# One routing pass for both sequences, a ring of 24 tiles, weight splits on VectorE

## The chip, the cores and the metric

The kernel runs on one Trainium2 chip, on 8 cores that share nothing: each core takes two of the 16 sequences and writes their two outputs. The engines of a core are TensorE (PE, matrix products; PEld is its loading of weights), VectorE (DVE), ScalarE (ACT), GpSimd (POOL) and SyncE (SP), which issues most transfers. The metric is the device time of the slowest core in microseconds (us). The profile was taken on the slowest core of one execution.

## The reference

A core has x of 2 sequences, 512 rows of 128 numbers each. With xn the normalised x, the result is x + attention(xn) + ffn(xn):

```
q, k, v = xn Wq' + bq, xn Wk' + bk, xn Wv' + bv     (16 heads of 8)
attention = softmax(causal(q k' / sqrt(8) + alibi)) v, then Wo, bo

scores = sigmoid(xn gate_w')                  (32 experts)
choice = scores + gate_bias; per row: the best 2 of 4 groups of 8 experts
         (a group's score is the sum of its two best), then the best 8 experts
weights = scores of these 8, divided by their sum, times 2.5
ffn = sum over the experts of weight * down_e(silu(gate_e xn) * up_e xn) + a shared expert
```

The kernel evaluates all 32 experts for every row and multiplies each by its weight, which is zero outside the best 8.

## The kernel before, in words

**Units.** Two experts (64 wide each) make a unit of 128; the shared expert is one more. A sequence has 17 units (`UNITS`), the core 34 (`ALL_UNITS`), and a loop over `STEPS` runs one unit a step: k = 0 to 33. In step k TensorE projects unit k: three passes for the gate and three for the up half (`project_unit`, L931 to L933 in `three_passes`; the operands are split into a rounded part and a remainder, so a product takes hi·hi, hi·lo, lo·hi). ScalarE applies silu to the gate half (`gate`, L463) into a tile of the ring `hidden`, and VectorE multiplies the up half into the same tile (`hide`, L733). Gate and up each have two banks, so the gate half of unit k waits for `gate` of unit k-2 and its up half for `hide` of unit k-2. GpSimd then multiplies the tile by the experts' weights (`weigh`, L384; not for the shared unit) and TensorE multiplies it by the down matrix and adds it up (`down`, L998).

**Lag.** `schedule()` says which units are weighed in step k: none up to step `LAG`, then two a step until it has caught up. A down runs `DOWN_LAG` = 3 units behind. The ring has `HIDDEN_RING` tiles; silu of unit k waits for the down of unit k - `HIDDEN_RING`. What is left after step 33 is done in a tail, in which the first products of the attention are strewn (`MAXIMA_BEFORE`, `SCORES_BEFORE`).

**Weights of the projections** come in five chunks (`W_CHUNKS`: units 0-1, 2-4, 5-8, 9-12, 13-16, used by both sequences). ScalarE rounds each (`round_w`, L442 and L443, in the steps `ROUND_W_AT`), GpSimd takes the remainder (`split_w`, L374), and TensorE waits for it before the chunk's first unit.

**Routing.** TensorE makes the logits of a sequence (`logits`), ScalarE a tanh (L452), and VectorE works out the weights in 12 pieces (`score_experts` to `weigh_experts`, L660 to L727), once per sequence, strewn over the steps by the table `ROUTING_AT`: sequence 0 in steps 0 to 8, sequence 1 in steps 12 to 20. VectorE is strictly in order: a step is `hide(k)`, then the pieces of step k. The result is transposed (L952), copied out by ScalarE (L456), written to memory (L325) and read back by SyncE, spread over the partitions, in 16 chunks of two units (`spread_weights`, L308, two transfers each) into a ring of 4 chunks. Chunk c is fetched when chunk c-4 has been weighed.

**Second sequence and attention inputs.** Sequence 1 is normalised on VectorE in steps 8 and 9 (`variance`, `normalise`, L630 to L644, with a power on GpSimd, L367), transposed in step 11. k and q of a sequence are projected in the steps `QK_AT`, rounded by ScalarE (`round_qk`, L503, L505), split by GpSimd (`split_qk`, L389), and copied into rows by SyncE (`fill_rows`, L318). ScalarE's second `round_qk` waits for GpSimd's first `split_qk`. VectorE and ScalarE set heads apart (L755, L485) in steps 21 to 33.

After the tail a loop over 8 groups of 4 heads does the attention (scores, exponentials, products; TensorE busy throughout).

Of the kernel before, what the change touches and what calls it, by code (L numbers as in the profile page):

```python
# [44 lines left out]
LAG, END_LAG = 15, 2  # L45
HIDDEN_RING = 17
# [48 lines left out]
def program(nc, dram):  # L95
    with ExitStack() as outer:
# [21 lines left out]

        passing = held("passing", [P, S])
# [14 lines left out]
        weights = hidden[:, 0:TILES * PER, :].rearrange("p (n j) s -> p n j s", n=TILES)  # L134


        with ExitStack() as inner:
# [13 lines left out]
            TG = TILES * N_GROUP  # L151
# [5 lines left out]
            group_score = early("group_score", [P, TILES, N_GROUP])  # L157
            beats = [early(f"beats{d}", [P, TILES, N_GROUP + d]) for d in (1, 2, 3)]
            net = [early(f"net{d}", [P, TILES, N_GROUP]) for d in (1, 2, 3)]
            group_on = early("group_on", [P, TILES, N_GROUP])  # L160
            top8 = early("top8", [P, TILES, TOP_K])
            w_sum = early("w_sum", [P, TILES])
# [36 lines left out]
        wt_out, spread_in = [sem(f"wt_out{b}") for b in range(B)], [sem(f"spread_in{n}") for n in range(SPREAD_RING)]  # L199
# [20 lines left out]

        LAST_ROUND = ALL_UNITS - HIDDEN_RING
# [6 lines left out]
        K_APART_AT, MAXIMA_AT, MAX_TURN_AT, Q_APART_AT = ((21, 22, 22, 22), (25, 29, 33, 31)), (23, 24, 25, 27, 28), 30, (31, 31, 30, 31)  # L228
# [7 lines left out]
        early = [(-1, 0, ("xt", 0)), (XT1, 0, ("xt", 1))] + [(k, 1, ("logits", b)) for b, k in enumerate(LOGITS)] + [(k, 2, ("wt", b)) for b, k in enumerate(SPREAD_AT)]  # L236
        MISC = [use for _, _, use in sorted(early)] + [("ffn", 0), ("max", 0)]
# [43 lines left out]
        def _(sp):  # L281
# [17 lines left out]
            def spread_weights(c):  # L299
# [5 lines left out]
                assert k >= SPREAD_AT[b]  # L305
# [15 lines left out]
            for k, weighing in STEPS:  # L321
                if k in SPREAD_AT:
                    b = SPREAD_AT.index(k)
                    sp.wait_ge(misc_free, MISC_FREE["wt", b])
                    sp.dma_start(dram["wt"][b].rearrange("e (t p) -> t e p", t=TILES), wt[:, b, :]).then_inc(wt_out[b], 16)  # L325
                    sp.wait_ge(wt_out[b], 16)
                    if b == 0:

                        sp.wait_ge(w_split, 2 * len(W_CHUNKS))
                        for sent in range(SPREAD_RING):  # L330
                            spread_weights(sent)
                        sent = SPREAD_RING
# [26 lines left out]
        def _(pool):  # L359
# [9 lines left out]
            def split_w(c):  # L369

                at = slice(W_CHUNKS[c][0] * P, W_CHUNKS[c][1] * P)
                for n, (raw_w, hi, lo) in enumerate(((wg_raw, wg_hi, wg_lo), (wu_raw, wu_hi, wu_lo))):
                    pool.wait_ge(w_rounded, 2 * c + n + 1)
                    pool.tensor_tensor(lo[:, at], raw_w[:, at], hi[:, at].bitcast(F32), ALU.subtract).then_inc(w_split, 1)  # L374
# [938 lines left out]
```

## Time and profile before

| | us |
|---|---|
| median of 3 runs (range) | 196.3 (195.97 to 198.66) |
| the profiled execution | 197.44 |
| its span on the slowest core, core 6 | 195.7 |
| busy in the span: PE / DVE / ACT / POOL | 178.0 / 127.5 / 103.8 / 102.6 |

The profiled execution takes 1.74 us more than its span, and is 1.1 us above the median. Rows of the timeline give start, duration, engine, line, operation and operands in us from the span's start; a bracket holds the idle time of that engine just before and what ended it. A row with xN merges N instructions. The chain of waits is the chain of work that ended last, followed back from the end.

### The profile page before, as it was taken

To read this page: it belongs to the slowest core of one execution; us is meant where nothing else is said; L and a number is where in the kernel's file an instruction comes from. 1 tells how busy PE (TensorE), PEld (TensorE's weight loads), DVE (VectorE), ACT (ScalarE), POOL (GpSimd) and SP (SyncE) were. 2 spreads that over 40 slices of the span, in tenths; PEclk is the share of its full clock that TensorE was granted. 3 is DMA by queue.
4 is the path that set the end of the run, shared out by engine and by line. 5 is a ranking of instruction groups with operands and counts; after the bars stand their busy time and mean duration, and the time that the engine had idled before them with its cause. 6 is when DMAs were issued, how large, how long until landed. Compare 5 with 4: busy or idle time off the path is not lost.

```text
span 195.7 us, 2720 instructions; the slowest of 8 cores (190.9 to 195.7 us)
## 1 busy us (share of the span) xinstructions
PE 178.0 (91%) x872; PEld 110.6 (57%) x872; DVE 127.5 (65%) x270; ACT 103.8 (53%) x203; POOL 102.6 (52%) x110
## 2 busy tenths in 40 slices
PE   5698099996999997999999999999999999998993
PEld 2285077684666654666766664737464647463542
DVE  2349967989561448354557558888888887885202
ACT  2378215455211531231264547787878786787960
POOL 3647700206992499995255931849493938422100
PEclk9969859999999999999999999999999999999999
DMA  5999300059999929887000000303031201000001
GB/s 120 245 288 268 93 0 2 11 125 221 229 174 240 201 68 223 210 203 169 0 0 0 3 0 0 82 9 75 14 66 25 60 0 54 5 0 0 0 3 54
DMA packets 11750, 17.32 MB, mean 89 GB/s; under 512 B 1976, under 2 KB 5432, under 8 KB 11576
## 3 DMA queue, kind: packets, MB, share of 16 engines
q1 hardware_dynamic: 11688, 16.63, 36.6%
q0 software_dynamic: 48, 0.52, 1.0%
q8 instruction: 7, 0.11, 0.3%
q14 instruction: 7, 0.06, 0.1%
HBM read 13.35 MB, written 0.66 MB: 72 GB/s over the span
## 4 chain that ended last, share of the span: by engine, by line
PE 66%; DVE 18%; ACT 7%; issue 4%; DMA 2%; POOL 1%; POOLq 0%; SPq 0%; DVEq 0%; ACTq 0%
PE sums_ps L998 14%; PE score_pair L1048 9%; PE sums_ps L1075 6%; PE quad L931 6%; PE quad L933 6%; PE quad L932 6%; DVE gate_up L755 5%; PE quad L1027 5%; ACT hidden L554 3%; ACT kq_rows L477 3%; PE quad L1016 3%; PE misc_ps L927 2%; DMA const<-in_const 2%; DVE hidden L733 2%; PE score_pair L1027 1%
## 5 line engine op out<-in xcount | busy, mean ns | idle before, releaser
L554 ACT ACTIVATE hidden<-score_pair 128x512 f32<-128x512 f32 x76 | 43.7, 598 | 16.7 <-PE score_pair L1048 14.9
L463 ACT ACTIVATE hidden<-quad 128x512 f32<-128x512 f32 x34 | 20.4, 599 | 53.1 <-PE quad L933 53.0
L384 POOL TENSOR_TENSOR hidden<-hidden,raw 128x512 f32<-128x512 f32 x32 | 41.0, 1304 | 12.7 <-DVE hidden L733 10.6
L733 DVE TENSOR_TENSOR hidden<-quad,hidden 128x512 f32<-128x512 f32 x34 | 23.3, 690 | 29.3 <-PE quad L933 26.7
L931 PE MATMUL quad<-xt_hi,gate_up 128*128 128x512 f32 x66 | 34.7, 525 | 7.4 <-DVE hidden L733 7.4
L778 DVE TENSOR_REDUCE parts<-quad 128x4 f32<-128x1024 f32 x28 | 33.9, 1223 | 6.9 <-PE quad L1027 6.6
L427 POOL TENSOR_SCALAR_AFFINE_SELECT hidden<-hidden 128x512 f32<-128x512 f32 x28 | 17.8, 636 | 32.3 <-ACT hidden L554 32.3
L998 PE MATMUL sums_ps<-hidden,wd 128*128 128x512 f32 x68 | 32.8, 592 | 0.0
L1048 PE MATMUL score_pair<-gate_up,kq_rows 120*128 120x512 f32 (+1 forms) x76 | 32.0, 453 | 0.5 <-ACT hidden L554 0.2
L932 PE MATMUL quad<-xt_hi,gate_up 128*128 128x512 f32 x66 | 27.1, 411 | 0.0
L933 PE MATMUL quad<-xt_lo,gate_up 128*128 128x512 f32 x66 | 27.1, 411 | 0.0
L410 POOL TENSOR_TENSOR gate_up<-kq_rows,const 128x512 fp32r<-128x512 f32 x24 | 24.5, 1041 | 0.0
L1027 PE MATMUL quad<-gate_up,kq_rows 120*128 120x512 f32 x70 | 23.9, 408 | 0.1
L1075 PE MATMUL sums_ps<-hidden,values 128*32 128x256 f32 (+3 forms) x240 | 21.4, 436 | 0.7 <-ACT hidden L554 0.4
L931 PEld LDWEIGHTS quad<-xt_hi,gate_up 128*128 128x128 f32 x66 | 13.2, 199 | 14.9 <-DVE hidden L733 8.7
L1048 PEld LDWEIGHTS score_pair<-gate_up,kq_rows 120*128 120x128 f32 (+1 forms) x76 | 13.9, 190 | 13.6 <-ACT hidden L554 6.8
L755 DVE TENSOR_SCALAR gate_up<-kq_rows,const 128x512 fp32r<-128x512 f32 x29 | 16.6, 626 | 3.0 <-ACT kq_rows L477 2.5
L998 PEld LDWEIGHTS sums_ps<-hidden,wd 128*128 128x128 f32 x68 | 12.5, 189 | 7.5 <-issue 5.0
L932 PEld LDWEIGHTS quad<-xt_hi,gate_up 128*128 128x128 f32 x66 | 13.2, 200 | 6.2 <-issue 4.1
L1027 PEld LDWEIGHTS quad<-gate_up,kq_rows 120*128 120x128 f32 x70 | 13.2, 190 | 3.3 <-issue 1.0
L933 PEld LDWEIGHTS quad<-xt_lo,gate_up 128*128 128x128 f32 x66 | 13.0, 197 | 3.2
L374 POOL TENSOR_TENSOR gate_up<-raw,gate_up 128x512 fp32r<-128x512 f32 (+2 forms) x10 | 10.9, 1108 | 5.0 <-ACT gate_up L442 5.0
(138 smaller groups left out, 204.7 us busy)
## 6 DMA issues: line engine op xcount, KB each, us to landing
raw<-wt_rows SPq DMA_DIRECT2D x32, 256.0 KB, 4.6
kq_rows<-kq_split SPq DMA_DIRECT2D x24, 128.0 KB, 2.9
wd<-in_wd SPq DMA_DIRECT2D x1, 1088.0 KB, 13.0
raw<-in_wg SPq DMA_DIRECT2D x3, 256.0 KB, 6.2
raw<-in_wu SPq DMA_DIRECT2D x3, 256.0 KB, 8.1
x_rows<-in_x SPq DMA_DIRECT2D x2, 256.0 KB, 4.1
kq_rows<-in_fixed POOLq DMA_DIRECT2D x1, 512.0 KB, 10.3
out<-result SPq DMA_DIRECT2D x1, 256.0 KB, 2.3
```

Of the source, the lines that this page charges most:

```text
L384: pool.tensor_tensor(slot, slot, spread[:, c % SPREAD_RING, r % CHUNK, :], ALU.mult).then_inc(weighted, 1)
L554: act.activation(weights[:, kb, :, qb * P:(qb + 1) * P], bank("score", n, p).rearrange("p (j q) -> p j q", j=PER), ACT.Exp).then_inc(score ...
L733: V.tensor_tensor(slot, up_ps[k % 2], slot, ALU.mult).then_inc(hidden_full, 1)
L755: V.tensor_scalar(out[n % 2][:, j, :], rows[n % GROUPS].bitcast(F32), const[:, own + j:own + j + 1], None, ALU.mult).then_inc(done, 1)
L778: V.tensor_reduce(out[:, (4, 5, 3, None, 2)[r], :], ps.rearrange("p i (j k) -> p j i k", j=PER), AX.XY, ALU.max, negate=True).then_inc(don ...
L931: pe.matmul(out, lhs[0], rhs[0], start=True, stop=False)
L932: pe.matmul(out, lhs[1], rhs[0], start=False, stop=False)
L933: return pe.matmul(out, lhs[0], rhs[1], start=False, stop=True)
L998: pe.matmul(ffn_ps[:, :], wd[:, tile(u)], hidden[:, k % HIDDEN_RING, :], start=u == 0, stop=u == UNITS - 1).then_inc(summed, 1)
L1027: last = pe.matmul(out.rearrange("p (j k) -> p j k", j=PER), q_rows[g][0:ROWS, tile(qb)], k_apart[n % 2][0:ROWS, :, tile(kb)], start=True, ...
L1048: last = pe.matmul(out.rearrange("p (j q) -> p j q", j=PER), k_rows[n % GROUPS][rows, tile(kb)], q_apart[n % 2][rows, :, tile(qb)], start= ...
L1075: last = pe.matmul(out[32 * j:32 * j + 32, (first - start) * P:(end - start) * P], values[:, b, at:at + 32], weights[:, kb, j, first * P:e ...
```

## The change

- Routing runs once for both sequences, on tiles of twice the width, in 13 pieces in steps 7 to 17 (`match_replace` of the second four tiles is a piece of its own). One transpose pair, one copy, one pair of writes; the spread transfers for both sequences start in step 19 instead of 10 and 21.
- `LAG` 15 becomes 22 and the ring 17 becomes 24: no unit is weighed before step 23's list, the first down is in step 24 (before: step 17), and 15 downs remain for the tail (before: 6). `weights` of the attention lie in other tiles of the ring.
- `split_w` moves from GpSimd to VectorE: chunk 0 and 1 before the loop, the others after `hide` of steps 0, 2 and 4. `round_w` of the last three chunks is in steps 1, 2, 4 (before 1, 3, 4).
- The second sequence's `variance` runs on VectorE before the loop, its normalisation on GpSimd; its transposes are in step 3 (before 11), its logits in step 5 (before 12).
- k and q of sequence 0 are projected in steps 9 and 10 (before 12 and 13), values in 12 and 14 (before 17 and 18), and SyncE's copies into rows come ahead of the spread transfers. GpSimd's load of the fixed rows is behind the second normalisation.
- GpSimd waits once for the first group's maxima (`FIRST_MAXIMA_AT`), before weighing unit 18.
- ScalarE calls silu once on a single column ahead of its first rounding, and exp once behind step 33.

```diff
-LAG, END_LAG = 15, 2
-HIDDEN_RING = 17
+LAG, END_LAG = 22, 2
+HIDDEN_RING = 24
...
-        weights = hidden[:, 0:TILES * PER, :].rearrange("p (n j) s -> p n j s", n=TILES)
+        weights = [hidden[:, HIDDEN_RING - (n + 1) * PER:HIDDEN_RING - n * PER, :] for n in range(TILES)]
...
-            TG = TILES * N_GROUP
+            TG = ALL_TILES * N_GROUP
...
-        XT1, LOGITS, SPREAD_AT = 11, (0, 12), (10, 21)
-
-        ROUND_W_AT, ROUND_ATTENTION_AT = (1, 3, 4), 7
-        SPLIT_ATTENTION_AT, QK_AT, VALUES_AT, ROWS_AT = 10, ((12, 13), (19, 21)), (17, 18), (12, 13, 15, 18)
...
-        MAXIMA_BEFORE, SCORES_BEFORE, EXPONENTIALS_BEFORE = (1, 2), (1, 4), (2, 2)
-
-        NORMALISE_AT = (8, 9, 11)
-        ROUTING_AT = ((0, 0, 1, 1, 3, 3, 4, 5, 6, 6, 7, 8), (12, 12, 12, 12, 12, 12, 12, 13, 13, 17, 19, 20))
+        XT1, LOGITS, SPREAD_AT = 3, (0, 5), 19
+
+        ROUND_W_AT, ROUND_ATTENTION_AT = (1, 2, 4), 6
+        SPLIT_ATTENTION_AT, QK_AT, VALUES_AT, ROWS_AT = 7, ((9, 10), (19, 20)), (12, 14), (11, 12, 13, 14)
...
+        FIRST_MAXIMA_AT = 32
+        MAXIMA_BEFORE, SCORES_BEFORE, EXPONENTIALS_BEFORE = (1, 3), (6, 9), (2, 2)
+
+        NORMALISE_AT = 4
+        SPLIT_W_AT = (0, 2, 4)
+        ROUTING_AT = (7, 8, 9, 10, 11, 12, 13, 14, 15, 16, 16, 17, 17)
...
+                if k == SPREAD_AT:
+                    sp.wait_ge(misc_free, MISC_FREE["wt", 0])
+                    for b in range(B):
+                        sp.dma_start(dram["wt"][b].rearrange("e (t p) -> t e p", t=TILES), wt[:, b, :]).then_inc(wt_out, 16)
+                    sp.wait_ge(wt_out, B * 16)
...
+            def normalise_second():
+                pool.wait_ge(misc_full, MISC_READY["xt", 0])
+                pool.wait_ge(has_rstd, 2)
+                for i in range(TILES):
+                    pool.tensor_scalar(xn[:, i, :], x_rows[:, TILES + i, :], mean_var[:, i, 0:1], rstd[:, i:i + 1], ALU.subtract, ALU.mult).then_inc(has_xn, 1)
...
             inverse_deviation(0)
-            split_w(0)
+            inverse_deviation(1)
+            normalise_second()
 
             pool.dma_start(kq_rows[R_MAX:, :, :, :], dram["fixed"]).then_inc(fixed_in, 16)
-            for c in range(1, len(W_CHUNKS)):
-                split_w(c)
-            inverse_deviation(1)
             for k, weighing in STEPS:
+                if k == FIRST_MAXIMA_AT:
+                    pool.wait_ge(max_split, 1)
...
+            act.wait_ge(zeroed, 1)
+            act.activation(warm[:, 0:1], values[:, 0, 0:1], ACT.Silu)
...
+            act.activation(warm[:, 1:2], values[:, 0, 1:2], ACT.Exp)
...
-                        act.wait_ge(summed, LAST_ROUND + (kb + 1) * PER)
+                        act.wait_ge(summed, HIDDEN_RING - kb * PER)
...
+            def split_w(c):
+                at = slice(W_CHUNKS[c][0] * P, W_CHUNKS[c][1] * P)
+                for n, (raw_w, hi, lo) in enumerate(((wg_raw, wg_hi, wg_lo), (wu_raw, wu_hi, wu_lo))):
+                    dve.wait_ge(w_rounded, 2 * c + n + 1)
+                    V.tensor_tensor(lo[:, at], raw_w[:, at], hi[:, at].bitcast(F32), ALU.subtract).then_inc(w_split, 1)
...
-            def score_experts(b):
-                dve.wait_ge(misc_free, MISC_FREE["logits", b])
...
+            def score_experts():
+                dve.wait_ge(misc_free, MISC_FREE["logits", B - 1])
                 dve.wait_ge(small_in, 32)
-                then(V.tensor_scalar(th[:, of(b), :], th[:, of(b), :], 0.5, 0.5, ALU.mult, ALU.add))
-                then(V.tensor_tensor(choice[:, of(b), :], th[:, of(b), :], over_tiles(gate_b[:, :], E), ALU.add))
...
+                then(V.tensor_scalar(th[:, :, :], th[:, :, :], 0.5, 0.5, ALU.mult, ALU.add))
+                then(V.tensor_tensor(choice[:, :, :], th[:, :, :], over_tiles(gate_b[:, :], E), ALU.add))
...
             normalise(0)
+            split_w(0)
             split_inputs(0)
...
+            split_w(1)
+            variance(1)
...
+            def transpose_weights():
+                pe.wait_ge(has_w_row, 1)
+                take_misc("wt", 0)
+                for b in range(B):
+                    last = pe.transpose(misc_ps[:, b * P:(b + 1) * P], w_row[:, of(b), :].rearrange("p t e -> p (t e)"), ident)
+                last.then_inc(misc_full, 1)
```

The order on VectorE from the first normalisation (L644, L647 after) on, `hide` being L733 and L747, `split_w` L653, `variance` L630 and L633, after. Before:

```order
L644 TENSOR_SCALAR passing<-x_rows,mean_var,rstd 128x128 x4
L648 TENSOR_TENSOR xt_lo<-xt_raw,xt_hi 128x512
L733 TENSOR_TENSOR hidden<-quad,hidden 128x512
L660 TENSOR_SCALAR th<-th 128x128
L661 TENSOR_TENSOR choice<-th,gate_b 128x128
L665 TENSOR_TENSOR hi1<-choice 128x64
L666 TENSOR_TENSOR lo1<-choice 128x64
L733 TENSOR_TENSOR hidden<-quad,hidden 128x512
L669 TENSOR_TENSOR hi2<-hi1 128x32
L670 TENSOR_TENSOR lo2a<-hi1 128x32
L671 TENSOR_TENSOR lo2b<-lo1 128x32
L672 TENSOR_TENSOR lo2<-lo2a,lo2b 128x32
```

On VectorE at the same place now (`variance` keeps L633 and L636 there):

```order
L647 TENSOR_SCALAR passing<-x_rows,mean_var,rstd 128x128 x4
L653 TENSOR_TENSOR gate_up<-raw,gate_up 128x256 x2
L657 TENSOR_TENSOR xt_lo<-xt_raw,xt_hi 128x512
L653 TENSOR_TENSOR gate_up<-raw,gate_up 128x384 x2
L633 BN_STATS stats<-x_rows 128x6 x4
L636 BN_AGGR mean_var<-stats 128x2 x4
L638 TENSOR_SCALAR var_eps<-mean_var 128x4
L747 TENSOR_TENSOR hidden<-quad,hidden 128x512
L653 TENSOR_TENSOR gate_up<-raw,gate_up 128x512 x2
L747 TENSOR_TENSOR hidden<-quad,hidden 128x512 x2
L653 TENSOR_TENSOR gate_up<-raw,gate_up 128x512 x2
L747 TENSOR_TENSOR hidden<-quad,hidden 128x512 x2
```

The routing of sequence 0 left the first steps, and ten splits and the second variance took its place; the routing now stands behind `hide` of step 7.

GpSimd from the inverse deviation (L367) to the first weighing (L384) before:

```order
L367 TENSOR_TENSOR rstd<-var_eps,const 128x4
L374 TENSOR_TENSOR gate_up<-raw,gate_up 128x256 x2
L395 DMA kq_rows<-in_fixed 32x4096
L374 TENSOR_TENSOR gate_up<-raw,gate_up 128x384 x2
L374 TENSOR_TENSOR gate_up<-raw,gate_up 128x512 x6
L367 TENSOR_TENSOR rstd<-var_eps,const 128x4
L389 TENSOR_TENSOR kq_split<-passing,kq_split 128x512 x2
L384 TENSOR_TENSOR hidden<-hidden,raw 128x512 x9
```

GpSimd over the same part of the program now (L373 is the second normalisation, L388 `split_qk`, L383 `weigh`):

```order
L367 TENSOR_TENSOR rstd<-var_eps,const 128x4 x2
L373 TENSOR_SCALAR passing<-x_rows,mean_var,rstd 128x128 x4
L395 DMA kq_rows<-in_fixed 32x4096
L388 TENSOR_TENSOR kq_split<-passing,kq_split 128x512 x4
L383 TENSOR_TENSOR hidden<-hidden,raw 128x512 x32
```

The ten splits are gone from GpSimd, all four splits of k and q stand ahead of the first weighing, and the 32 weighings follow each other.

SyncE's transfers behind the last parameter before (L325 writes the routing's result, L308 spreads it, L318 fills rows):

```order
L325 DMA wt_rows<-wt 4x32x128
L308 DMA raw<-wt_rows 64x2x512 x8
L318 DMA kq_rows<-kq_split 32x1024
L318 DMA kq_rows<-kq_split 32x2x512 x2
L318 DMA kq_rows<-kq_split 32x1024
L318 DMA kq_rows<-kq_split 32x2x512 x2
```

SyncE's transfers at the same place now (L326, L309, L319):

```order
L319 DMA kq_rows<-kq_split 32x1024
L319 DMA kq_rows<-kq_split 32x2x512 x2
L319 DMA kq_rows<-kq_split 32x1024
L319 DMA kq_rows<-kq_split 32x2x512 x2
L326 DMA wt_rows<-wt 4x32x128 x2
L309 DMA raw<-wt_rows 64x2x512 x32
```

The rows of sequence 0 are filled first, and all 32 spread transfers stand in one run.

## Rows read from the trace of the kernel before

**Rows 1.** Head of the page.

```profile
span 195.7 us, 2720 instructions; the slowest of 8 cores (190.9 to 195.7 us)
```

**Rows 2.** PE's waits on core 6: total us, times, longest.

```profile
PE quad L931 <- DVE hidden L733: 7.4, 3, 5.6
PE score_pair L1027 <- DVE gate_up L755: 1.4, 1, 1.4
```

**Rows 3.** Unit 1 to last down, core 6: length, busy by engine, clock, DMA.

```profile
13.42:114.29 100.87, 91.75 (x339) 62.22 (x339) 65.16 (x159) 37.64 (x69) 59.16 (x48) 0.97 0.54 123
```

**Rows 4.** Timeline of core 6, steps 1 to 5.

```profile
15.81 1.16 DVE L669 TENSOR_TENSOR hi<-hi 128x32 f32<-128x32 f32 x1
...
18.43 4.95 POOL L374 TENSOR_TENSOR gate_up<-raw,gate_up 128x512 fp32r<-128x512 f32 x4 [0.27 <-ACT gate_up L442]
...
23.45 1.29 DVE L733 TENSOR_TENSOR hidden<-quad,hidden 128x512 f32<-128x512 f32 x2
...
24.20 0.79 PE L931 MATMUL quad<-xt_hi,gate_up 128*128 128x512 f32 x1 [5.58 <-DVE hidden L733]
```

**Rows 5.** Two stretches on every core (columns as in 3): cores 0, 2, 6.

```profile
18.50:24.20 5.70, 3.63 (x15) 2.29 (x13) 5.43 (x18) 2.43 (x5) 2.77 (x3) 1.00 0.78 203
...
18.50:24.20 5.70, 3.98 (x11) 2.60 (x10) 5.49 (x17) 1.73 (x3) 3.15 (x4) 0.54 0.77 204
...
24.20:29.90 5.70, 5.70 (x13) 4.45 (x14) 3.82 (x18) 0.78 (x2) 0.00 (x0) 0.50 0.00 0
```

**Rows 6.** Timeline of core 6, routing of sequence 1 in steps 12 and 13.

```profile
41.43 0.23 DVE L660 TENSOR_SCALAR th<-th 128x128 f32<-128x128 f32 x1 [0.21 <-ACT th L452]
...
44.51 1.30 POOL L389 TENSOR_TENSOR kq_split<-passing,kq_split 128x512 fp32r<-128x512 f32 x1 [7.64 <-ACT kq_split L505]
44.62 1.23 DVE L693 TENSOR_TENSOR net<-net 128x16 f32<-128x16 f32 x1
...
46.88 0.69 DVE L733 TENSOR_TENSOR hidden<-quad,hidden 128x512 f32<-128x512 f32 x1
```

**Rows 7.** Groups by line and form: busy us, mean ns of one, idle before.

```profile
L648 DVE TENSOR_TENSOR xt_lo<-xt_raw,xt_hi 128x512 fp32r<-128x512 f32 x2 | 1.4, 692 | 1.7 <-ACT xt_raw L448 1.5
L661 DVE TENSOR_TENSOR choice<-th,gate_b 128x128 f32<-128x128 f32 x2 | 0.6, 293 | 0.1
L665 DVE TENSOR_TENSOR hi<-choice 128x64 f32<-128x64 f32 x2 | 0.4, 224 | 0.1
L705 DVE MAX8 top<-in_groups 128x8 f32<-128x32 f32 x8 | 0.9, 180 | 0.0
L384 POOL TENSOR_TENSOR hidden<-hidden,raw 128x512 f32<-128x512 f32 x32 | 41.0, 1304 | 12.7 <-DVE hidden L733 10.6 <-DMA raw<-wt_rows 2.2
```

**Rows 8.** Timeline of core 6: starts of two units and two pairs of downs.

```profile
30.46 0.40 PE L931 MATMUL quad<-xt_hi,gate_up 128*128 128x512 f32 x1
...
31.86 0.40 PE L931 MATMUL quad<-xt_hi,gate_up 128*128 128x512 f32 x1
...
61.28 1.88 PE L998 MATMUL sums_ps<-hidden,wd 128*128 128x512 f32 x4
...
64.40 1.88 PE L998 MATMUL sums_ps<-hidden,wd 128*128 128x512 f32 x4
```

**Rows 9.** Timeline: ScalarE's second rounding, behind GpSimd.

```profile
45.84 0.69 ACT L503 ACTIVATE passing<-score_pair,bq 128x512 f32<-128x512 f32 x1 [0.55 <-POOL kq_split L389]
```

**Rows 10.** SyncE: the write, the spreads' issues, and their landing.

```profile
37.28 0.70 SPq L325 DMA_DIRECT2D wt_rows<-wt  x1
...
39.87 5.22 SPq L308 DMA_DIRECT2D raw<-wt_rows  x8
...
DMA to landing us min/median/max: 3.7/4.6/8.0
```

**Rows 11.** VectorE sets heads apart, in step 22 and in the attention.

```profile
72.25 3.59 DVE L755 TENSOR_SCALAR gate_up<-kq_rows,const 128x512 fp32r<-128x512 f32 x3
...
121.18 1.28 DVE L755 TENSOR_SCALAR gate_up<-kq_rows,const 128x512 fp32r<-128x512 f32 x3
```

More of the change, by code:

```diff
@@ L703, in best_experts, with take_experts @@
-            def best_experts(b):
-                for i in range(TILES):
-                    last = V.max(top8[:, i, :], in_groups[:, b * TILES + i, :])
+                then(V.tensor_tensor(grp(in_groups), grp(choice), on, ALU.mult))
+                then(V.tensor_scalar(in_groups[:, :, :], in_groups[:, :, :], 0.0, None, ALU.add))
+            def best_experts():
+                for i in range(ALL_TILES):
+                    last = V.max(top8[:, i, :], in_groups[:, i, :])
                 then(last)
-            def take_experts(b):
+            def take_experts():
@@ L719, in sum_weights, with take_more_experts, mark_experts @@
-            def sum_weights(b):
-                rows = taken[:, of(b), :]
+            def take_more_experts():
+                for i in range(TILES, ALL_TILES):
+                    last = V.match_replace(taken[:, i, :], top8[:, i, :], in_groups[:, i, :], NEVER)
+                then(last)
+            def mark_experts():
+                rows = taken[:, :, :]
+                then(V.tensor_tensor(rows, rows, in_groups[:, :, :], ALU.not_equal))
+                then(V.tensor_tensor(rows, rows, th[:, :, :], ALU.mult))
@@ L837, in _ @@
             normalise(0)
+            split_w(0)
             split_inputs(0)
-            pieces = (score_experts, pair_off, pair_winners, group_scores, compare_groups, net_wins, mask_groups, best_experts, take_experts, mark_experts, sum_weights, weigh_experts)
-            beside = [(SPLIT_ATTENTION_AT, split_attention, None)] + list(zip(NORMALISE_AT, (variance, normalise, split_inputs), (1, 1, 1)))
-            beside += [(k, piece, b) for b in range(B) for k, piece in zip(ROUTING_AT[b], pieces)]
+            split_w(1)
+            variance(1)
+            pieces = (score_experts, pair_off, pair_winners, group_scores, compare_groups, net_wins, mask_groups, best_experts, take_experts, take_more_experts, mark_experts, sum_weights, weigh_experts)
+            beside = [(SPLIT_ATTENTION_AT, split_attention, None)] + [(NORMALISE_AT, split_inputs, 1)] + [(at, split_w, 2 + c) for c, at in enumerate(SPLIT_W_AT)]
+            routing = list(zip(ROUTING_AT, pieces))
             for k, weighing in STEPS:
@@ L858, in _ @@
                         piece(b)
+                for at, piece in routing:
+                    if at == k:
+                        piece()
                 for j in range(PER):
@@ L1074, in multiply @@
                         at = (kb * HEADS + g * PER + j) * (DH + 1)
-                        last = pe.matmul(out[32 * j:32 * j + 32, (first - start) * P:(end - start) * P], values[:, b, at:at + 32], weights[:, kb, j, first * P:end * P],
+                        last = pe.matmul(out[32 * j:32 * j + 32, (first - start) * P:(end - start) * P], values[:, b, at:at + 32], weights[kb][:, j, first * P:end * P],
                                          start=kb == 0, stop=kb == end - 1)
@@ L1135, in _ @@
                     logits(LOGITS.index(k))
-                if k in SPREAD_AT:
-                    transpose_weights(SPREAD_AT.index(k))
+                if k == SPREAD_AT:
+                    transpose_weights()
                 for b in range(B):
```

94 lines of the change are left out of this document (37 added, 57 removed).

## The prediction

> **What bounds the kernel now.** I read the head of the page first, then the waits of TensorE, then the stretch with the units, then the timeline where TensorE stood. The cores end between 190.9 and 195.7 us although they do the same work [rows 1], so part of the time is lost to something that differs from core to core. On core 6 TensorE waited 7.4 us in three places for `hide` on VectorE, 5.6 of them at once, and 1.4 us for a head set apart on VectorE [rows 2]. From unit 1 to the last down it is busy for 91.75 of 100.87 us [rows 3]: 9.12 us are idle, and 8.8 of them are these two lines. So this stretch is TensorE's own work plus waits for VectorE; what can be won is the waits and what they do to the clock.
>
> The timeline shows where the long one comes from [rows 4]. In steps 1 to 3 VectorE does the small steps of the routing of sequence 0, tiles of 16 or 32 columns. They take 1.16 us each while GpSimd subtracts 128x512 tiles (`split_w`, four in 4.95 us); the 128x64 form of the same operation takes 0.224 us [rows 7]. `hide` of two units stands behind them and starts at 23.45; TensorE comes back at 24.20 after 5.58 us, and from 24.20 to 29.90 its granted clock is 0.50, its lower level of 1.2 GHz [rows 5]. 5.70 us at half the clock carry 2.85 us of work. On core 0 the same stretch kept 1.00, on core 2 it fell with waits of another pattern [rows 5]; that is the difference between the cores.
>
> That GpSimd is the cause shows a second time [rows 6]. In step 12 the routing of sequence 1 runs with GpSimd idle and each small step is short, until `split_qk` starts on GpSimd at 44.51: the next step of 16 columns takes 1.23 us. The Trainium skill (SBUF — State Buffer, section "SBUF: two separate sides") says that a VectorE operation with two SBUF inputs and a GpSimd operation that reads SBUF exclude each other for the whole instruction. The trace agrees: 1.23 us beside a GpSimd instruction of 1.30.
>
> **The change, part by part.**
>
> *Splits to VectorE.* GpSimd's ten subtractions go, and with them the 5.58 us, the 2.85 us behind it and the slow routing steps. VectorE gets ten subtractions; the 128x512 form costs 0.692 us there [rows 7]. Chunk 0 (two of 128x256, half of that each) lies between the first normalisation and the first product, which waits for ScalarE's copy anyway. Chunk 1 and the second variance stand before `hide` of unit 0, which was waiting for silu: I charge 0.5 us, between 0 and about 1.5. Chunk 2 holds `hide` of unit 1 until ScalarE has rounded it; TensorE may run two units of 1.40 us [rows 8] ahead, which hides nearly all: 0.5 us, between 0 and 1.4 (two subtractions). Chunks 3 and 4 are two steps apart and have spare time. A GpSimd instruction that overlaps here is the second normalisation; it is bounded by one `split_w` (about 1.24 us for 128x512, rows 4) for each of its four quarter-size instructions, and TensorE needs the result only in step 3.
>
> By the Trainium skill (SBUF — State Buffer, section "SBUF: two separate sides") the moved subtractions have two SBUF inputs and would themselves wait for the normalisation on GpSimd. At 1.24 us for each of the two splits in step 0 the sum would come out 2.5 us higher, if nothing covered it.
>
> *One routing pass.* Seven of the twelve pieces took 41.43 to 46.88 us, 5.45, of which 1.0 is the collision [rows 6]: 4.4 us. The other five are, by the rows' sizes, 8 operations like MAX8 (0.18), three of 128 columns (0.29) and five smaller ones (0.22) [rows 7]: an estimate of 3.3 us. So a pass costs 7.7 us for four tiles, 15.4 for both. Twice the width costs less than twice: from 64 to 128 columns an operation goes from 0.224 to 0.293 us [rows 7], so to 256 it adds about 0.14. Eight such operations, 1.1; the eight per-tile ones double, 1.4; the small ones 0.6: 10.8 us, an estimate, between 7.7 and 15.4.
>
> In steps 7 to 17 VectorE then has 11 `hide` of 0.65 (two in 1.29, rows 4), 7.1; the routing, 10.8; two moves of values, 1.4; the split of the attention weights, 0.6: 19.9 us. TensorE has 11 units of 1.40, k and q at half a unit each, and values at about a down each (0.86, half of 3.12 less 1.40, rows 8): 18.5 us. VectorE is later by 1.4 us. ScalarE's second rounding of k and q waits for GpSimd by 0.55 us [rows 9] and delays a silu and its `hide`: 0.6. Both end in TensorE's wait for the transposed weights in step 19: 2.0 us, between 0 and 6 (routing at 15.4). The 1.57 us of the same kind that stand in the 7.4 before are gone with the old places.
>
> *Later spread, longer lag.* From the transposed weights to the first weighed unit: transpose and copy 0.7 (estimate); the two writes, 0.65 for the second issue and 2.6 from issue to the first spread (39.87 less 37.28), 3.2; two spread issues of 0.65 and a landing of 4.6 behind the second, 5.3; one weighing of 1.3 [rows 7, 10]: 10.5 us. TensorE meanwhile has k and q of sequence 1 (1.4), units 20 to 24 (7.0), down 0 (0.9) and the first maxima (0.5): 9.8. A wait of 0.7 us; with the landing at 3.7 none, at 8.0 it is 4.1. Afterwards GpSimd needs 2.6 us for two units and TensorE 3.12 for a step [rows 8]. The 32 weighings take 41.7 us; TensorE, from down 1 on, nine steps of 3.12, a tail of 15 downs and some 5 us of maxima and scores, 46. So GpSimd is done 4 us early: that is the cover for `FIRST_MAXIMA_AT`, which I cost at nothing. In the old order GpSimd idled 10.6 us waiting for `hide` and 2.2 for a landing in this part [rows 7]; the transfers kept up.
>
> *k and q sooner, rows first on SyncE.* TensorE's work is the same. SyncE's 12 row copies now stand ahead of the spread; k and q are done in step 11, eight steps before the spread, so nobody waits. The set-apart heads of step 22 took 3.59 us for three beside weighing and take 1.28 in the attention [rows 11]. The weighing now begins after step 22, so the 1.4 us of TensorE go; one `split_qk` may still meet them (1.3).
>
> *Table loads, ring, tail.* The early silu and exp take a load each off ScalarE where TensorE had work: nothing. Ring 24 needs the down of unit k-24, which stands at most in the same step: nothing. The tail's 15 downs replace others in the loop: nothing.
>
> **The sum.** Removed: 9.12 and 2.85, 12.0 us. New: 0.5, 0.5, 2.0, 0.7, 3.7 us. Net 8.3 us. The profiled execution took 197.44, its span 195.7 and 1.74 around it: 189.1. It lay 1.1 us above the median of the runs: **188.0 us**. Core 0, which had no low clock, would gain 2.85 less but ends 4.8 earlier, so it does not decide.
>
> **The rivals.**
>
> 1. *The weights come late.* VectorE's merged pass costs twice a single one (15.4), or the eight spread transfers, issued at once, land after 8.0 us: TensorE waits 4.6 or 3.4 us longer, 192.6 or 191.4 us; 191 to 194. For it: routing and spread are now one chain for both sequences, where before the second sequence's was hidden behind the first's downs. Against it: the rows' slope with width, and the median landing.
>
> 2. *It doesn't do what it says.* The pass meets GpSimd again (`split_qk` twice at 1.3 us, set-apart heads once), landings are late too, and TensorE stands for as long as before in new places: 194 to 198. Against it: GpSimd has no other work between its second normalisation and the first weighing.
>
> 3. *Nothing new waits.* All 12.0 us less 0 to 1: 184.4 to 185.5. It asks that every cover holds.
>
> 4. *Slower: the clock falls in the paced stretch.* From step 7 to 19 TensorE follows VectorE and stands a little in every unit. On core 2 TensorE, busy for 3.98 of 5.70 us, ran at 0.54 [rows 5]. If it fell so here, W us at the lower level would cost W/2, of which the 2.0 us of waiting are already paid. The 21 us of TensorE's work in these steps would take 42: 19 us more, 207. It ends slower than before from W = 21 us on. Against it: core 0 stood for 2.07 of the same 5.70 us and kept 1.00 [rows 5], and here TensorE is busy for nine tenths.
>
> **How the numbers follow.** The forecast, 185.5 to 191: 0.58. Rival 1: 0.20. Rival 2: 0.10. Rival 3: 0.07. Rival 4: 0.05. Two per cent, about what a measurement of this kernel tells from no change, is 3.9 us: faster means below 192.4. That is the forecast, rival 3 and about half of rival 1: 0.76. Within it: the other half and most of rival 2: 0.18. Slower by over 2%: 0.06. The range reaches from rival 3 to the far end of rival 1: 184.5 to 194.0; it leaves out rival 4 and most of rival 2.
>
> **What would show it.** Right: no wait of TensorE over 2 us before step 19, its clock at 1.00 from unit 1 on, small routing steps at about 0.2 us; the long wait for `hide` gone; one wait of 1 to 3 us for the transposed weights in step 19; one of at most 2 for the first weighing; the three set-apart heads of step 22 in about 1.3 us; GpSimd done weighing before the last downs. Wrong: routing steps still at 1.2 us without `split_qk` beside them, a wait of over 4 us for the weights or the first landing, TensorE waiting for GpSimd in the tail, or a clock of 0.5 in steps 7 to 19.

## The result, and the profile after

The changed kernel takes **190.94 us** (median of 4, 190.43 to 192.04) and the kernel before 196.13 us beside it (median of 4, 195.84 to 198.66). The ratio is 0.9734, 95% interval 0.9684 to 0.9784: faster by 2.7%. The forecast was 188.0 us, with a range of 184.5 to 194.0 and a chance of 0.76 for faster by over 2%. Ratios leave out executions in which one die ran longer at a lower clock or which took over 1.5% more than the kernel's fastest; medians and ranges hold every execution.

The profiled execution took 190.78 us. The head of its page, beside 195.7 in [rows 1]:

```profile
span 189.0 us, 2677 instructions; the slowest of 8 cores (186.4 to 189.0 us)
```

TensorE's waits on core 4, the slowest (line waited for, total us, times, longest):

```profile
PE misc_ps L959 <- POOL passing L373: 1.6, 2, 1.2
PE quad L951 <- DVE hidden L747: 1.3, 2, 1.0
PE sums_ps L1020 <- POOL hidden L383: 0.9, 1, 0.9
...
PE misc_ps L973 <- DVE w_row L741: 0.5, 1, 0.5
```

Against [rows 2]: the 7.4 us for `hide` are 1.3, the 1.4 for a set-apart head are gone. New is the first row: TensorE waits for the second normalisation, which now runs on GpSimd.

Unit 1 to the last down, then two stretches behind it (length, busy by engine PE, PEld, DVE, ACT, POOL, granted clock, DMA share, GB/s), to be read against [rows 3]:

```profile
11.33:107.62 96.29, 91.66 (x339) 61.10 (x339) 57.32 (x131) 38.90 (x72) 56.24 (x47) 0.98 0.52 136
107.62:111.27 3.65, 3.49 (x21) 2.31 (x23) 3.14 (x3) 1.97 (x4) 0.64 (x1) 1.00 0.00 0
111.27:189.00 77.73, 72.98 (x496) 40.43 (x496) 55.22 (x95) 58.35 (x122) 36.17 (x46) 1.00 0.11 28
```

The span is 6.70 us shorter. The stretch gives 4.58 of them (100.87 to 96.29): its idle time fell from 9.12 to 4.63. Unit 1 starts 2.09 us sooner (11.33 against 13.42). That is luck of the core, not the change: over the eight cores unit 1 starts at 11.29 to 13.45 us before and at 11.33 to 13.62 after, 12.5 in the mean both times. The rest of the program is as long as it was (81.4 us).

The start, timeline of core 4 (start, length, engine, line, operation; in brackets the wait ahead of it):

```profile
14.30 0.69 DVE L747 TENSOR_TENSOR hidden<-quad,hidden 128x512 f32<-128x512 f32 x1
...
15.05 0.50 PE L951 MATMUL quad<-xt_hi,gate_up 128*128 128x512 f32 x1 [1.03 <-DVE hidden L747]
15.69 4.28 POOL L373 TENSOR_SCALAR passing<-x_rows,mean_var,rstd 128x128 f32<-128x128 f32 x4 [0.19 <-POOL rstd L367]
...
17.31 1.28 DVE L653 TENSOR_TENSOR gate_up<-raw,gate_up 128x512 fp32r<-128x512 f32 x2
...
19.24 0.33 PE L959 MATMUL misc_ps<-const,passing 128*128 128x128 f32 x1 [1.19 <-POOL passing L373]
...
20.02 0.47 PE L959 MATMUL misc_ps<-const,passing 128*128 128x128 f32 x1 [0.45 <-POOL passing L373]
20.15 0.78 PE L951 MATMUL quad<-xt_hi,gate_up 128*128 128x512 f32 x1
```

The four instructions of the normalisation start at 15.69; the third and fourth transpose stand for them by 1.19 and 0.45, together 1.64 us. The second and the third of the four, shown by themselves:

```profile
16.88 0.79 POOL L373 TENSOR_SCALAR passing<-x_rows,mean_var,rstd 128x128 f32<-128x128 f32 x1
17.66 1.53 POOL L373 TENSOR_SCALAR passing<-x_rows,mean_var,rstd 128x128 f32<-128x128 f32 x1
```

The third starts while the two splits of step 2 run on VectorE, from 17.31 to 18.59, and ends 0.6 us behind them; the splits take 0.68 each, no longer than the same form in [rows 7]. Over the eight cores 16 of these instructions start with no split running and take 0.78 to 0.80 us, and 16 start beside one and take 1.19 to 1.83. So the splits that moved to VectorE hold the normalisation on GpSimd: without them four of 0.79 would end at 18.85, and TensorE would have stood for about half a us (an estimate from these rows).

What follows, cores 3 and 4 over 16 to 24 us (columns as above):

```profile
16.00:24.00 8.00, 6.02 (x30) 4.35 (x28) 5.14 (x9) 4.90 (x10) 5.03 (x5) 1.00 0.66 196
16.00:24.00 8.00, 6.22 (x22) 4.36 (x21) 4.11 (x8) 4.15 (x9) 4.65 (x5) 0.79 0.63 180
```

Core 3 stood for as long and kept its clock; core 4 fell to 0.79 in the mean, which costs 6.22 times 0.21, 1.3 us.

The routing and the step behind it, timeline of core 4:

```profile
33.83 0.18 DVE L684 TENSOR_TENSOR hi<-hi 128x32 f32<-128x32 f32 x1
...
34.38 1.31 POOL L388 TENSOR_TENSOR kq_split<-passing,kq_split 128x512 fp32r<-128x512 f32 x1 [13.74 <-ACT kq_split L504]
34.48 1.27 DVE L688 TENSOR_TENSOR group_score<-hi,lo 128x32 f32<-128x32 f32 x1
...
41.99 0.84 DVE L714 MAX8 top<-in_groups 128x8 f32<-128x32 f32 x8
...
49.32 0.44 PE L973 MATMUL misc_ps<-const,w_row 128*128 128x128 f32 x2 [0.48 <-DVE w_row L741]
```

Small steps take 0.2 us; one meets `split_qk` and takes 1.27. TensorE waits 0.48 us for the transposed weights.

First weighing and pause, the same timeline:

```profile
57.01 1.27 DVE L769 TENSOR_SCALAR gate_up<-kq_rows,const 128x512 fp32r<-128x512 f32 x3
...
59.10 7.42 POOL L383 TENSOR_TENSOR hidden<-hidden,raw 128x512 f32<-128x512 f32 x6 [1.92 <-DMA raw<-wt_rows]
...
79.72 20.56 POOL L383 TENSOR_TENSOR hidden<-hidden,raw 128x512 f32<-128x512 f32 x16 [0.32 <-DVE max_cols L809]
```

Three heads are set apart in 1.27 us instead of 3.59 [rows 11]. The pause costs GpSimd 0.32 us; it is done weighing at 100.28, 7.3 us ahead of the last down.

### The profile page after: what moved, and what is told of

Same layout as the page of the kernel before. It is cut to its first block, busy times and chain, and to the rows that moved or that the text cites. A ratio compares the mean times of both kernels' runs of the same rounds, so it can differ in the third digit from the quotient of the medians.

```text
span 189.0 us, 2677 instructions; the slowest of 8 cores (186.4 to 189.0 us)
## 1 busy us (share of the span) xinstructions
PE 176.6 (93%) x872; PEld 108.2 (57%) x872; DVE 119.6 (63%) x244; ACT 102.5 (54%) x203; POOL 95.8 (51%) x104
## 4 chain that ended last, share of the span: by engine, by line
PE 65%; DVE 8%; DMA 7%; ACT 7%; POOL 4%; issue 3%; SPq 3%; POOLq 0%; ACTq 0%; DVEq 0%
PE sums_ps L1020 15%; PE score_pair L1070 9%; PE sums_ps L1097 6%; PE quad L951 6%; PE quad L953 6%; PE quad L952 6%; PE quad L1049 5%; DMA raw<-in_wu 4%; ACT hidden L557 4%; DVE gate_up L769 3%; ACT kq_rows L476 3%; PE quad L1038 3%; DMA raw<-wt_rows 3%; PE misc_ps L947 2%; POOL passing L373 2%
## 5 line engine op out<-in xcount | busy, mean ns | idle before, releaser
L383 POOL TENSOR_TENSOR hidden<-hidden,raw 128x512 f32<-128x512 f32 x32 | 40.4, 1300 | 2.7 <-DMA raw<-wt_rows 2.3
L747 DVE TENSOR_TENSOR hidden<-quad,hidden 128x512 f32<-128x512 f32 x34 | 23.3, 689 | 24.5 <-PE quad L953 22.0
L1020 PE MATMUL sums_ps<-hidden,wd 128*128 128x512 f32 x68 | 32.2, 595 | 1.0 <-POOL hidden L383 0.9
L951 PE MATMUL quad<-xt_hi,gate_up 128*128 128x512 f32 x66 | 31.6, 478 | 1.5 <-DVE hidden L747 1.3
L953 PE MATMUL quad<-xt_lo,gate_up 128*128 128x512 f32 x66 | 26.5, 402 | 0.0
L952 PE MATMUL quad<-xt_hi,gate_up 128*128 128x512 f32 x66 | 26.5, 401 | 0.0
L388 POOL TENSOR_TENSOR kq_split<-passing,kq_split 128x512 fp32r<-128x512 f32 x4 | 5.2, 1306 | 31.3 <-ACT kq_split L504 31.3
L1020 PEld LDWEIGHTS sums_ps<-hidden,wd 128*128 128x128 f32 x68 | 12.5, 189 | 11.7 <-issue 7.4
L769 DVE TENSOR_SCALAR gate_up<-kq_rows,const 128x512 fp32r<-128x512 f32 x29 | 15.6, 589 | 3.0 <-ACT kq_rows L476 2.5
L951 PEld LDWEIGHTS quad<-xt_hi,gate_up 128*128 128x128 f32 x66 | 12.9, 196 | 7.8 <-DVE hidden L747 2.7
L952 PEld LDWEIGHTS quad<-xt_hi,gate_up 128*128 128x128 f32 x66 | 12.9, 195 | 4.6 <-issue 2.4
```

The costliest lines, as they stand in the source:

```text
L383: pool.tensor_tensor(slot, slot, spread[:, c % SPREAD_RING, r % CHUNK, :], ALU.mult).then_inc(weighted, 1)
L747: V.tensor_tensor(slot, up_ps[k % 2], slot, ALU.mult).then_inc(hidden_full, 1)
L951: pe.matmul(out, lhs[0], rhs[0], start=True, stop=False)
L952: pe.matmul(out, lhs[1], rhs[0], start=False, stop=False)
L953: return pe.matmul(out, lhs[0], rhs[1], start=False, stop=True)
L1020: pe.matmul(ffn_ps[:, :], wd[:, tile(u)], hidden[:, k % HIDDEN_RING, :], start=u == 0, stop=u == UNITS - 1).then_inc(summed, 1)
```

## The experiments

**The second normalisation.** Two kernels take its wait away in different ways: one puts it on VectorE, one leaves it on GpSimd and reads it two steps later.

```diff
-            normalise_second()
...
+    beside = [..., (1, normalise, 1)] + ...
```

> The changed kernel with one difference: the second normalisation runs on VectorE in step 1 instead of on GpSimd. Theory: GpSimd took 4.28 us for it, TensorE waited 1.64 us in the transposes of step 3 and then ran at half clock until 22.85; on VectorE it takes 1.1 us. Both waits and the low clock go, VectorE's 1.1 us costs at most 0.5: 188.0 to 189.0 us, the transposes start without a wait over 0.5. Rival: VectorE is the pace of steps 7 to 17 and the wait in step 3 is only taken over by later waits for hide and for the transposed weights: 190.5 to 191.5, with those waits longer by 1.5 to 3 us.

```diff
-        XT1, LOGITS, SPREAD_AT = 3, (0, 5), 19
+        XT1, LOGITS, SPREAD_AT = 5, (0, 6), 19
-        NORMALISE_AT = 4
+        NORMALISE_AT = 6
```

> The changed kernel with the second sequence's transposes in step 5 instead of 3, its logits and split in step 6; the normalisation stays on GpSimd. Theory: GpSimd is done at about 20.0 us, TensorE reaches the transposes at about 20.5, so the wait of 1.64 us and the low clock behind it are gone without any work moved: 188.0 to 189.0 us. Rival (as for the run before): 190.5 to 191.5. If this one is fast and the normalisation on VectorE is not, VectorE's time is what costs there.

On VectorE: 190.45 us (188.86 to 192.02), ratio 0.9606, interval 0.9512 to 0.9700, from the two executions at 188.9. In the other two, at 192.0, one or two cores ended at 189.2 to 190.3. On such a core (core 4 of the profiled execution) TensorE no longer stands for the transposes, but longer for the first weighing:

```profile
PE sums_ps L1019 <- POOL hidden L383: 2.5, 1, 2.5
```

So what the normalisation on VectorE is worth stays open. Read in step 5: 188.99 us (187.99 to 190.35), ratio 0.9615, 0.9540 to 0.9691. The timeline of the second kernel, GpSimd's normalisation and the transposes, which stand for nothing now:

```profile
15.71 4.28 POOL L373 TENSOR_SCALAR passing<-x_rows,mean_var,rstd 128x128 f32<-128x128 f32 x4 [0.19 <-POOL rstd L367]
...
20.48 0.60 PE L959 MATMUL misc_ps<-const,passing 128*128 128x128 f32 x4
```

The normalisation is as long as before, only its reader moved, and the kernel is 2.0 us faster than the changed one by the medians (2.7 in a second measurement below), of the 2.9 that waiting and clock cost. Its waits show where some of it went, to the first weighing (0.9 in the changed kernel):

```profile
PE sums_ps L1020 <- POOL hidden L383: 1.7, 1, 1.7
PE quad L951 <- DVE hidden L747: 1.2, 2, 0.9
```

**The splits.** The kernel before, with the ten subtractions on VectorE and nothing else changed (`split_w` behind the first normalisation and behind `hide` of steps 1, 3 and 4):

> The kernel before with one part of the change alone: the ten splits of the projection weights on VectorE (chunks 0 and 1 ahead of the loop, the others in steps 1, 3, 4), routing, ring and lag as before. Theory: the small routing steps of sequence 0 take about 0.2 instead of 1.2 us, the wait of 5.58 us shrinks; but routing (7.7 us) and six splits (4.1) now share VectorE in nine steps with hide (5.9), 17.7 us for 12.6 of TensorE, so some 3 us of waits for hide remain: 192 to 194.5 us. Rival A: the splits are the whole gain, 190.5 to 191.5. Rival B: they give nothing alone, since VectorE gets as late as it was, 195.5 to 197.

193.72 us (193.00 to 194.12), ratio 0.9858, 0.9781 to 0.9935. That is about half of the whole gain. Its waits:

```profile
PE quad L930 <- DVE hidden L729: 4.8, 5, 1.6
...
PE score_pair L1026 <- DVE gate_up L751: 1.6, 1, 1.6
```

The 5.58 us at once are gone, but VectorE still has the routing of sequence 0 among the first `hide`. The rest is left to the other parts of the change, the routing's new place among them; no run here separates these. The other half of the question is what makes a small step long, so the kernel before was also run with its splits left on GpSimd, but cut to 128 columns each:

```diff
+                    for u in range(*W_CHUNKS[c]):
+                        part = slice(u * P, (u + 1) * P)
+                        last = pool.tensor_tensor(lo[:, part], ...)
```

> The kernel before with GpSimd's splits cut into pieces of 128 columns (34 instructions instead of 10), nothing moved. Theory: a VectorE step with two inputs waits for the end of the GpSimd instruction that is running, so with pieces of about 0.35 to 0.45 us the small routing steps beside them take 0.3 to 0.6 us instead of 1.16 to 1.33, and the wait of 5.58 us in step 5 shrinks to 1 to 3: 192.5 to 194.5 us. Rival: the two engines share the bandwidth, or small steps are slow there for another reason; then they stay at 1.0 to 1.3 us, and with GpSimd no faster the kernel takes 195.5 to 198.

194.63 us (194.25 to 195.39), ratio 0.9907, 0.9879 to 0.9935. Timeline:

```profile
20.03 6.74 POOL L376 TENSOR_TENSOR gate_up<-raw,gate_up 128x128 fp32r<-128x128 f32 x16 [0.32 <-ACT gate_up L445]
20.15 0.37 DVE L682 TENSOR_TENSOR group_score<-hi,lo 128x16 f32<-128x16 f32 x1
```

GpSimd does the same columns, in pieces of 0.42 us (6.74 by 16), and the small steps that meet one take 0.37 to 0.50 us where they took 1.15 to 1.33: a step is held for one GpSimd instruction, not slowed by what GpSimd moves. TensorE's longest wait for `hide` fell from 5.58 to 1.6 us.

**The early table loads.** The two `warm` activations taken out:

> The changed kernel without the two early activations that load the tables of silu and exp. My theory: each load of 1.28 us returns to ScalarE, one ahead of the first silu, where TensorE already waits for the hide of unit 0 (1.03 us), the other ahead of the first exp, behind the last downs; TensorE waits up to 1.3 us more in each place if ScalarE is late there: 190.9 to 192.5 us. Rival, as the prediction had it: nothing changes at all, 190.5 to 191.3 us with the same waits.

192.63 us (191.47 to 192.86), ratio 0.9792, 0.9737 to 0.9846; the interval overlaps that of the changed kernel. Its loads on ScalarE's timeline:

```profile
11.96 1.28 ACT L462 ACT_TABLE_LOAD   x1
...
101.07 1.28 ACT L553 ACT_TABLE_LOAD   x1 [6.30 <-PE score_pair L1066]
```

The load at 11.96 stands directly ahead of the first silu, and a wait of TensorE of 0.72 us for ScalarE's silu, new, follows. Ahead of the second load ScalarE had been idle for 6.30 us, and no new wait follows it. The price of about 1 us is near what the spread allows to see; "no change at all" is the less likely reading.

**The lag.** First weighing two steps earlier:

```diff
-LAG, END_LAG = 22, 2
+LAG, END_LAG = 20, 2
```

> The changed kernel with the first weighed unit two steps earlier (LAG 20 in place of 22). My theory: the first weighing waits for a transfer (1.92 us) that starts at a fixed point, so TensorE loses most of two units' cover of 1.40 us each at the first down: its wait of 0.94 us becomes 2.5 to 3.8 us and the time 192.5 to 194 us, with three quarters or more of the wait in one place. Rival: TensorE's wait moves ahead but the two units that it no longer did early are done later in the shade of GpSimd's weighings, so the time stays at 190.5 to 191.5 us.

198.38 us (196.63 to 199.22), ratio 1.0082, 1.0046 to 1.0117: the whole gain is gone, and 0.8% more. The wait is where it was expected, and larger; its row, and windows of the slowest core:

```profile
PE sums_ps L1020 <- POOL hidden L383: 4.8, 2, 4.4
```

```profile
58.00:64.00 6.00, 2.07 (x2) 0.50 (x2) 1.22 (x4) 0.00 (x0) 3.75 (x4) 0.63 0.92 223
64.00:70.00 6.00, 5.98 (x16) 3.54 (x17) 0.69 (x1) 0.60 (x1) 6.00 (x5) 0.80 0.84 224
```

GpSimd waits 4.88 us for the first transfer, until 60.25, about as late as in the changed kernel (59.10), so the chain of transfers has its own time and TensorE has to have work until then. My theory had the wait and left out what follows it, a clock of 0.63 and 0.80 and one `split_qk` between the first two weighings.

**Variance and normalisation later on VectorE**, with the transposes in step 5:

```diff
+    beside = [..., (1, variance, 1), (3, normalise, 1)] + ...
```

> The changed kernel with the second variance and the second normalisation on VectorE behind the hides of units 1 and 3, and the second transposes in step 5. My theory: the wait for GpSimd's normalisation (1.64 us) and the low clock behind it (about 1.35 us) go, as in the kernel with the transposes in step 5 alone (188.99), and the variance no longer stands ahead of the hide of unit 0 (wait of 1.03 us to about 0.4): 188.0 to 189.2 us. Rival: the two pieces on VectorE, 1.1 us and about 1 us, delay the hides of units 2 to 4 and the chunks of splits behind them, TensorE waits there for 1 to 2 us in place of it, and the time is 189.5 to 191 us.

190.61 us (190.14 to 192.71), ratio 0.9725, 0.9634 to 0.9816: the time of the rival, but not by its cause. In the profiled execution seven cores end at 184.8 to 186.4 and core 7 at 189.1, by a wait of 2.1 us for the first normalisation, whose x landed at 5.12 there and at 4.26 on core 6. Windows of cores 6 and 7, from 13 to 20 us:

```profile
13.00:20.00 7.00, 6.22 (x25) 4.15 (x24) 6.28 (x20) 5.48 (x11) 1.68 (x2) 1.00 0.86 280
13.00:20.00 7.00, 7.00 (x25) 5.86 (x24) 4.03 (x11) 3.75 (x9) 0.00 (x0) 0.60 0.87 288
```

The edit does what it should where the clock holds, and one core of eight that loses 2.8 us at 0.60 in the start sets this execution's time. The time is the slowest core's, so a gain on seven cores is not seen.

**The pause.** I had costed it at nothing, and it is taken out:

```diff
-                if k == FIRST_MAXIMA_AT:
-                    pool.wait_ge(max_split, 1)
```

> The changed kernel without the pause in GpSimd's run of weighings. My theory: the pause waited 0.32 us, and GpSimd is done weighing 7 us before the last down, so it is worth nothing either way: 190.4 to 191.5 us, no wait of TensorE for a weighing in the last downs. Rival: the pause keeps GpSimd's 1.3 us weighings out of VectorE's split of the maxima; without it the two meet, TensorE waits 1 to 3 us for the first maxima or the score heads that follow, and the time is 192 to 194 us.

Both theories missed: the median is **203.86 us** (191.09 to 205.41, 5 executions). In one execution all cores ended by 189.4 us; in the others two to six cores ended at 198.7 to 203.7 and the rest at 186.5 to 190.2, on both dies. That profile was of the execution without a long core, so it was run once more for its trace, beside the kernel with the transposes in step 5, without and with the pause:

> The changed kernel without the pause once more, to see in the trace where single cores lose 12 to 15 us (in the runs before, single cores ended at 198 to 204 us and the others at 185 to 190). Theory A: behind the missing pause GpSimd's weighings follow each other without a gap, and a VectorE step of the first maxima, or the head set apart behind it, does not get in between two of them but stands for many of them; a slow core shows one VectorE instruction of 16 columns of 5 us or more in steps 31 to 40, TensorE standing behind it for 5 to 10 us, and a granted clock of 0.50 behind that. Theory B: the time is lost at another place, for instance in the wait for a weighing at the first down, and the maxima take at most 1.3 us a step on every core.

> The changed kernel with the second transposes in step 5 and without the pause. If the missing pause is what costs 12 to 15 us (theory A of the run beside it), this kernel loses as much: a median of 199 to 204 us, with some cores at 198 or more and others at 184 to 188. If the loss came from the chip or from something that the moved transposes change, it stands at 188 to 190.5 us like the kernel with the transposes in step 5 and the pause.

> The changed kernel with the second transposes in step 5 and the pause kept, beside the one without it. Theory: as measured before, 188 to 190.5 us, no core above 191 us, and a ratio to the kernel before of 0.954 to 0.969. Rival: the earlier figure was that of a chip on which all was a little faster, and it stands at 190 to 191.5 us, no better than the changed kernel itself.

The first took 203.53 us, with four cores at 200.1 or more and four at 189.0 or less. The second took 200.53 us (198.97 to 201.91, 6 executions), with cores at 196 to 200 in each. The third 188.28 us (187.16 to 207.75, 5 executions), ratio 0.9589, 0.9559 to 0.9620. So the pause is worth some 12 us (12.9 and 12.3 by the medians), and the earlier gain with step 5 came back. Timeline of core 7 of the first, a long one:

```profile
74.61 17.24 POOL L383 TENSOR_TENSOR hidden<-hidden,raw 128x512 f32<-128x512 f32 x14
...
76.72 15.15 DVE L799 TENSOR_TENSOR parts<-parts 128x8 f32<-128x8 f32 x1
91.90 0.17 DVE L805 CAST max_cols<-parts 128x16 fp32r<-128x16 f32 x1
...
92.34 0.47 PE L1058 MATMUL misc_ps<-const,max_cols 128*128 128x128 f32 x1 [10.76 <-DVE max_cols L807]
92.61 3.62 PE L1018 MATMUL sums_ps<-hidden,wd 128*128 128x512 f32 x4
...
92.96 2.67 POOL L383 TENSOR_TENSOR hidden<-hidden,raw 128x512 f32<-128x512 f32 x2 [1.12 <-DVE hidden L745]
```

A VectorE step of 8 columns (`split_maxima`, two inputs in SBUF) stands for 15.15 us while GpSimd weighs on without a gap. It ends within 0.05 us of GpSimd's run, at 91.85, and that run ends only because the next units need `hide`, which is queued behind the standing step. TensorE stands for 10.76 us, and its four downs then take 3.62 us instead of 1.88. The same step on core 6:

```profile
76.42 0.17 DVE L799 TENSOR_TENSOR parts<-parts 128x8 f32<-128x8 f32 x1
76.62 1.22 DVE L805 CAST max_cols<-parts 128x16 fp32r<-128x16 f32 x1
```

There it gets in at once, and each following step after one weighing. Over both kernels the step took 14.7 to 15.8 us on seven of the profiled cores and at most 1.35 on the other nine. To see whether a gap is what lets it in, the pause was moved one step on (`FIRST_MAXIMA_AT = 33`; the step is L801 there):

> The changed kernel with the pause one step later, so that GpSimd weighs two more units (2.6 us) before it stops for the split of the maxima. If a VectorE step of the first maxima gets in at the first gap of GpSimd's run, however long it has stood (my theory), the stall that took 14.7 to 15.8 us without a pause now ends at the later pause: a step of 8 or 16 columns takes 3 to 6.5 us on some cores, TensorE waits 0 to 2 us for the split and loses some clock behind it, and the time is 191 to 195 us with no core above 196. If what counts is that the weighings of exactly this step are held back, the stall comes back in full: cores at 198 or more and a time of 199 to 205 us.

191.32 us (190.89 to 207.70), ratio 0.9737, 0.9671 to 0.9803. Timeline of core 4:

```profile
70.15 8.73 POOL L383 TENSOR_TENSOR hidden<-hidden,raw 128x512 f32<-128x512 f32 x7
...
74.42 4.47 DVE L801 TENSOR_TENSOR parts<-parts 128x8 f32<-128x8 f32 x1
```

The step stands for 4.47 us there (3.71 and 4.34 on two other cores) and ends at 78.89, with GpSimd's run at 78.88. Five cores have it in 1.03 or less. The stall lasts to the end of the run without a gap, as it did without the pause, and TensorE had enough work to cover 4.47 us but not 15. One of the five executions had a single core at 198.1 us, which my theory excludes; its trace was not kept, and it stays unexplained.

## Why the prediction was right, and where it was not

The mechanism and the side were right: what went away is what the sum removed, and the time lies in the range. The sum came out 2.9 us low. The stretch of the slowest core gave 4.58 us instead of the net 8.3; of the 3.7 missing, 2.1 came back by the luck of the start, and the step to the median added 1.3. Of the signs named for being right, two did not come: the clock was not at 1.00 from unit 1 on, and the wait in step 19 was not 1 to 3 us. The steps:

- **Removed, 12.0 us.** The idle time left as costed: of 7.4 and 1.4 us, 1.3 remain, which belong to the points on chunk 1 and on the routing. Why was shown by the kernel before with splits on VectorE, and that whole instructions exclude each other by the one with short splits.
- **The failed step: the second normalisation on GpSimd at nothing**, because "TensorE needs the result only in step 3". I did not work out when it starts and when step 3 comes: it starts behind the second variance at 15.69, and the transposes of step 3 begin at 17.65. It cost 1.64 us of waiting and 1.3 of clock, 2.9 together, and moving the reader by two steps gave 2.0 to 2.7 of that back. Its length was inside the bound as a whole (4.28 us against four times 1.24), but not instruction by instruction (0.79 to 1.53 against 1.24). The prediction's other price, 2.5 us if the moved subtractions waited for the normalisation, had the right meeting and the wrong side: the splits ran at 0.68 us, and the normalisation stood for them.
- **Chunk 1 and the variance ahead of `hide` of unit 0**: 0.5 costed, 1.03 measured, inside its bounds. Chunk 2: 0.5 costed, nothing to be seen.
- **The merged routing pass, 2.0 us**: mis-sized. The pass itself was well estimated (10.8; the groups of lines 669 to 741, whose overlapping ends count twice, add up to 11.3, 1.27 of it the collision with `split_qk`), but the two waits it leads to are 0.23 and 0.48, 0.7 us. VectorE's lateness was carried over from unit to unit only in part: it still stood idle for 0.61 us at 33.22 and for 0.97 at 37.70.
- **First weighing, 0.7 us**: 0.94. The kernel with a shorter lag shows how narrow this cover is.
- **The pause at nothing.** The wait was 0.32 us, GpSimd 7.3 us early instead of 4. But I took the pause for a wait that may cost something, and did not ask what happens without it. The sum is not touched, since the pause is there; my picture of the kernel was.
- **What the sum left out**: the start, 2.09 us shorter. Core 6 of before had a granted clock of 0.87 there, core 4 of after 1.00, and I did not look there. It is luck: over the cores it was 0.86 to 1.00 before and 0.91 to 1.00 after. Against it, of 6.0 us that idle time and clock give in the stretch, 4.58 arrived; 1.4 us of busy time I could not place.
- **The step to the median.** I subtracted 1.1 us because the profiled execution of before lay above its median. After, it lies 0.16 below. A profiled execution's place among its runs does not carry over, and without this the forecast would have been 189.1.

Rival 1 (weights late) did not come: 0.48 us in place of over 4. Of rival 2, one collision of its three came. Rival 4 did not come in steps 7 to 19 (granted clock 1.00 from 24 to 57 us on every core), though the clock fell behind a wait of 1.64 us on core 4.

## What to carry to other kernels

When a piece moves to an idle engine, do not only ask whether its result is needed "later": write down when it starts, how long that engine's own form of it takes, what on VectorE it will meet, and when the reader gets there. A long run of GpSimd instructions that read SBUF can need a gap wherever a two-input VectorE step on TensorE's path stands beside it; one semaphore wait of 0.3 us was worth 12. On eight cores the slowest sets the time, so look at the spread over the cores before trusting a gain that only most of them show.

## What the runs showed of the hardware

- A VectorE step can stand for far longer than one GpSimd instruction: 15.15 us, twelve weighings, on some cores, and 0.17 us at the same place on others. The Trainium skill (SBUF — State Buffer, section "SBUF: two separate sides") says of the shared port pair that the one that starts first "gets the pair for the whole instruction; the other fully blocks". The short splits agree (0.37 beside pieces of 0.42 us); in the long run the blocked step was not let in at the end of that instruction, and the measurement decides. What selects the core is open. The place at which the step arrives does not tell: 0.02 to 0.88 us into a weighing on the seven cores where it stands, 0.28 to 1.20 on the other nine.
- It goes the other way too: a normalisation on GpSimd that starts beside a split on VectorE stands for it, and for the next one behind it: 1.53 us on core 4 and 1.83 on core 6 in place of 0.79.
- The normalisation of a 128x128 tile takes 0.79 us on GpSimd with no split beside it and 0.28 on VectorE (1.12 for four). The Trainium skill (GPSIMD Engine Reference, section "4.1 Engine selection") calls one-input operations on GpSimd roughly line-rate; this one, with two scalars for each row, is 2.8 times as long as on VectorE. No run here has another width, so how much of that goes with the columns is not shown.
- The same wait let the clock fall on one core and not on another (0.79 on core 4 against 1.00 on core 3, for 6.2 and 6.0 us busy of 8). The 1.3 us that it costs are the difference between the ends of these two cores (189.0 and 187.7), and it was not settled what decides it.
